# Landmark attention in four lanes: the lanes' spacing set from six rounds to five

## The edit

The four lanes of the attention start five rounds apart instead of six. The instructions, their number and the waits between them in each lane stay as they were; what changes is the order in which the lanes' instructions stand in each engine's queue. The second phase keeps its spacing.

```diff
-            interleave([(pe_nystrom(n), dve_nystrom(n), act_nystrom(n), pool_nystrom(n)) for n in range(min(LANES, n_seq))], 6)
+            interleave([(pe_nystrom(n), dve_nystrom(n), act_nystrom(n), pool_nystrom(n)) for n in range(min(LANES, n_seq))], 5)
```

## The program it belongs to

```python
def _iterative_inv(mat, n_iter=6):
    I = jnp.eye(mat.shape[-1], dtype=mat.dtype)
    K = mat
    V = K.swapaxes(-1, -2) / jnp.max(jnp.sum(K, axis=-2))
    for _ in range(n_iter):
        KV = jnp.matmul(K, V)
        V = jnp.matmul(0.25 * V, 13.0 * I - jnp.matmul(KV, 15.0 * I - jnp.matmul(KV, 7.0 * I - KV)))
    return V
...
kernel_1 = jax.nn.softmax(jnp.einsum('bhld,bhmd->bhlm', Q, K_lm), axis=-1)
kernel_2 = jax.nn.softmax(jnp.einsum('bhmd,bhnd->bhmn', Q_lm, K_lm), axis=-1)
kernel_3 = jax.nn.softmax(jnp.einsum('bhmd,bhld->bhml', Q_lm, K), axis=-1)
X = jnp.matmul(jnp.matmul(kernel_1, _iterative_inv(kernel_2)), jnp.matmul(kernel_3, V))
```

## The kernel as it stood

| | before |
|---|---|
| median of 3 runs | 3295.2 us (3294.69 to 3299.05) |
| profiled execution | 3292.4 us, span 3291.1 us |
| TensorE busy (PE) | 2789.5 us, 85% |
| VectorE busy (DVE) | 2132.8 us, 65% |
| ScalarE busy (ACT) | 1855.4 us, 56% |
| GpSimd busy (POOL) | 1265.5 us, 38% |

### One profiled run, no edit

How to read it: one execution, slowest core, us unless ns; L and a number is a source line. 1 busy time by engine, 2 the same in 40 slices (tenths; PEclk the granted TensorE clock), 3 DMA queues, 4 the chain that set the end, 5 groups by cost and what they waited for, 6 DMA issues and landing times.

```text
span 3291.1 us, 58740 instructions
## 1 busy us (share of the span) xinstructions
PE 2789.5 (85%) x21827; PEld 2204.7 (67%) x21827; DVE 2132.8 (65%) x6799; ACT 1855.4 (56%) x4759; POOL 1265.5 (38%) x1320
## 2 busy tenths in 40 slices
PE   4769999999999999996689876888768998589976
PEld 2348888888888888885367653667546675367754
DVE  4336666666666666664577676676776766766675
ACT  4644554454445544553467665676646766567664
POOL 2434443444334433442746105471044810357200
PEclk9999999999999999998789887998878999799996
DMA  1000000000000000001000000000000000000000
GB/s 30 1 1 1 1 1 1 1 1 1 1 1 1 1 1 1 1 1 61 13 1 1 1 3 10 3 1 1 1 10 4 1 1 1 10 4 1 1 1 7
DMA packets 18909, 15.83 MB, mean 5 GB/s; under 512 B 2880, under 2 KB 17344, under 8 KB 18624
## 3 DMA queue, kind: packets, MB, share of 16 engines
q1 hardware_dynamic: 18624, 12.07, 1.2%
HBM read 9.97 MB, written 2.10 MB: 4 GB/s over the span
## 4 chain that ended last, share of the span: by engine, by line
PE 29%; DVE 14%; ACT 5%; DMA 2%; POOL 1%; issue 1%; SPq 0%; DVEq 0%; POOLq 0%
PE psum L822 5%; DVE work L793 4%; PE psum L1221 3%; PE psum L1110 3%; PE psum L877 2%; PE psum L859 2%; PE psum L892 2%; PE psum L868 2%; PE psum L1230 2%; PE psum L1238 2%; ACT work L951 1%; PE psum L879 1%; DVE small L974 1%; PE psum L885 1%; DVE stream L734 1%
## 5 line engine op out<-in xcount | busy, mean ns | idle before, releaser
L626 POOL TENSOR_TENSOR a_turn<-a_turn,a_raw 128x544 f32<-128x544 f32 (+1 forms) x384 | 442.2, 1162 | 803.8 <-DVE a_raw L559 803.8
L410 PE MATMUL psum<-a_state 128*128 128x136 f32 x3072 | 412.3, 286 | 0.5 <-DVE a_state L565 0.5
L415 PE MATMUL psum<-a_raw 128*128 128x136 f32 x3072 | 405.8, 283 | 6.0 <-DVE a_raw L559 6.0
L415 PEld LDWEIGHTS psum<-a_raw 128*128 128x128 f32 x3072 | 373.7, 190 | 39.9 <-issue 28.1
L410 PEld LDWEIGHTS psum<-a_state 128*128 128x128 f32 x3072 | 379.8, 193 | 29.5 <-issue 28.5
L498 ACT ACTIVATE a_turn<-a_state 128x544 f32<-128x544 f32 (+1 forms) x320 | 181.4, 578 | 352.1 <-DVE a_state L565 350.5
L559 DVE SCALAR_TENSOR_TENSOR a_raw<-a_state,psum 128x544 f32<-128x544 f32 x384 | 275.2, 720 | 111.0 <-PE psum L410 106.6
L565 DVE SCALAR_TENSOR_TENSOR a_state<-psum,a_turn 128x544 f32<-128x544 f32 x320 | 230.0, 722 | 116.6 <-PE psum L415 67.3
L822 PE MATMUL psum<-b_wqkv,feat 128*128 128x512 f32 x384 | 218.6, 699 | 56.3 <-ACT work L908 50.3
L951 ACT ACTIVATE work<-work,small 128x128 f32<-128x128 f32 (+1 forms) x512 | 223.1, 510 | 36.5 <-DVE small L1009 35.7
L764 POOL TENSOR_TENSOR x<-x,stream 128x256 f32<-128x256 f32 x64 | 46.8, 732 | 484.9 <-DVE stream L734 484.9
(11 more groups left out here) (241 smaller groups left out, 6353.2 us busy)
## 6 DMA issues: line engine op xcount, KB each, us to landing
stream<-in_x SPq DMA_DIRECT2D x4, 512.0 KB, 6.4
x<-in_x SPq DMA_DIRECT2D x16, 128.0 KB, 2.1
out<-x SPq DMA_DIRECT2D x16, 128.0 KB, 1.8
b_wqkv<-in_b_wqkv SPq DMA_DIRECT2D x2, 768.0 KB, 5.0
f_w<-in_f_w SPq DMA_DIRECT2D x2, 341.0 KB, 5.7
b_rope<-in_b_rope SPq DMA_DIRECT2D x2, 256.0 KB, 4.3
b_wo<-in_b_wo SPq DMA_DIRECT2D x2, 256.0 KB, 5.6
d_w<-in_d_w SPq DMA_DIRECT2D x2, 256.0 KB, 3.3
```

The source lines that it names most:

```text
L410: mm = pe.matmul(out_of(j), st[:, j, 0:P], st[:, j, :], start=True, stop=True)
L415: mm = pe.matmul(out_of(j), diff[:, j, 0:P], diff[:, j, :], start=True, stop=True)
L626: pool.tensor_tensor(lin[:, :, columns], part[:, :, columns], diff[:, :, columns], ALU.subtract).then_inc(*did("pool.lin"))
```

## On the chip

New time over old: 0.9826, so faster.

The kernel with spacing 5 takes 3239.4 us (3235.0 to 3244.1, 4 runs) against 3296.0 us (3294.7 to 3299.1, 4 runs): ratio 0.9826, 95% interval 0.981 to 0.9841, or 57 us less. The profiled execution has a span of 3242.8 us (before: 3291.1); it is the slowest of its four, so the spans differ by 48 us only.

What follows compares the result with a forecast made beforehand. The prediction took the attention phase to be bound by TensorE, with only its waits to win. It summed 3295 - 22 - 5 + 12, about 3277 us, plus 2 for what it missed: 3279 us, range 3260 to 3302.

Steps and rivals of the forecast that it cites:

- the first wait: TensorE's 23.7 us of waits for GpSimd's masked copy of the next four heads, said to come from the six-round spacing.
- the second: TensorE's 18.6 us of waits for the masked copy of a new sequence, said to hang on an unchanged chain: 0.
- first term: Masked copy of the next four heads: at most one GpSimd subtraction of 1.3 us ahead, 22 us off the phase.
- The ramps: Start and end of the attention phase: three fewer rounds with few lanes, in which TensorE idles; 5 us off.
- thin rounds: Three of 24 rounds, two lanes feeding TensorE after doubled softmaxes: diff or state 0.25 us late, 12 us back.
- The rival to slower: Thin rounds after doubled softmaxes stall TensorE over 1 us each, 48 times, giving back about 55 us: 3323 us; slower 0.20.

## Looking back

### Why the prediction was right about the direction and the first wait, and wrong about the second

**The cause.** The kernel became 57 us faster (3296.0 to 3239.4 us) mainly because TensorE hardly waits any more for GpSimd's masked copies of the landmark rows: 48.5 us of waits became 10.6. Four lanes, each with a sequence of its own, take turns round by round in every engine's queue. With the lanes six rounds apart two of them are in the same half of an iteration, GpSimd has two subtractions of 1.3 us back to back, and the copy that a third lane's scores need comes behind them. Moving only the two copies (and the landmark sums ahead of one of them) one round earlier, with the lanes still six apart, took the kernel to 3250.8 us, ratio 0.9862 (0.9833 to 0.9891), that is 43 us. With lanes five apart and the copies early as well it took 3230.5 us, not the sum of the two gains: they remove the same wait.

**Direction and first term.** The prediction named this queue and forecast faster; that held. It took 22 us off for the copy between two groups of four heads. Moving that copy alone, with the lanes six apart, gave 26 us (3293.8 to 3268.0 us), so the mechanism and the size of the wait were about right. The reading that five apart leaves nearly nothing of it was not: behind one subtraction of 1.3 us the copy still comes 0.7 us late, in 12 waits instead of 36, and 8.2 of 23.7 us stayed.

**The step that failed.** "The wait at a new sequence hangs on a chain that the change leaves alone: 0". The chain is projection, two landmark sums on VectorE, masked copy on GpSimd, and its instructions are the same; but what stood in its way was the same queue. GpSimd's two subtractions are emitted ahead of this copy too. VectorE's sums ran beside them and were held until they ended; the second sum has a median of 1417 ns before and 284 ns after, the same operation on the same shape. The copy then began 0.2 us behind the subtractions. Whether the stretched sums or the copy's place in GpSimd's queue held it more can't be told: both let it go at the same time, and the moves below changed both. With lanes five apart the wait went from 24.8 us in 16 waits to 2.4 us in 2. With the lanes six apart, moving this copy and its sums as well as the first copy took the kernel from 3268.0 to 3250.8 us: 17 us for a term that the prediction put at nothing. The rows on VectorE and GpSimd around one such wait would have shown it: 0.8 and 1.4 us for 128 columns, where the two sums at the very start of the phase, with GpSimd idle, took 0.29 and 0.28.

The Trainium skill, "SBUF — State Buffer", section "SBUF: two separate sides", says that VectorE and GpSimd share a pair of ports as an exclusive lock, that whichever starts first holds it for a whole instruction, and that a VectorE operation with two SBUF inputs takes part in it against a GpSimd operation that reads SBUF. The trace agrees: the sums read two SBUF operands and end 0.15 us behind a GpSimd subtraction that began before them.

**A term that was missing.** Before, five stretches of 3.4 us at half the granted clock lay in the phase, each 1 to 2.5 us behind the end of a wait at a new sequence (1.55 us of idle each); they cost about 8.5 us by our estimate. The other eleven of the sixteen waits were followed by none. With only the copy between groups moved there were five again, one of them behind a 1.3 us wait for a third GpSimd copy; in the middle of the phase there were none in all profiles in which the waits at a new sequence were gone, with lanes five, six or seven apart. So waits and clock went together in the middle. Short waits of another kind can precede a drop as well: with both copies early and the lanes six apart, a stretch of 10 us at half clock near the end of the phase began 0.5 us behind a wait of 0.9 us. That the waits caused the five drops is the simplest reading, not shown: no run forced a drop by itself.

**The ramps.** 5 us were forecast; start and tail together became 15.3 us shorter. Some of that is waits of the same kind in the start (6.2 us of them before, 2.4 after). With both copies early and the lanes still six apart, the start alone was already 6.9 us shorter. What the three rounds fewer are worth was not isolated. Between the two kernels with both copies early, six and five apart, start and tail differ by 10.7 us, but the one at six had 20 us at half clock there, which can cost up to 10.

**What was paid back.** The prediction had 12 us back from thin rounds, in which only two lanes give TensorE work, as a diff or a state that comes late in VectorE's queue behind two maxima. Those rounds are there. The recorded waits rose by more, about 30 us: 18.8 for the state, 9.9 for ScalarE's copy of result rows, 1.4 for the diff. The 9.9 us are another queue's: that copy stands behind four exponentials that wait for a maximum. And not all of the 30 is loss. With the lanes five apart the score matmuls of two lanes stand side by side on different 32-row strips of the array and run interleaved, 1.49 instead of 1.93 us for a pair, and TensorE simply waits longer behind them. With the strips made the same by an edit that reads other heads' rows, which ends the overlap, the kernel took 3241.3 us, the same as 3239.4, and the three waits rose by 12.5 us only, 10.0 of them for the copied rows. So 13 us of the new waits in steady state are time that the overlap had freed and that nothing could use. That 12.5 meets the forecast 12 is luck: most of it lies in the queue that the forecast did not price.

The Trainium skill, "TensorE: Matmul & The Clock Gate", section "The mechanism" of part 3, says that a weight load overlaps with running matmuls only when it targets another row group. The two times above are in line with it: the overlap was there with different strips and gone with the same ones.

**The rival to slower** was that thin rounds stall TensorE over 1 us each, 48 times, which would have ended at 3323 us. At five the stalls came about as often but shorter: 50 waits for state, copied rows and diff, 0.74 us on average and 1.3 us at most, where there were 23 of 0.3 us before. At seven there were 48 waits of 0.75 us on a chain through ScalarE, and 3285.1 us. The name "odd distance" is therefore not what decides; which short chains fall into thin rounds does.

**The sum.** In steady state (39.2 us less) the waits for the copies fell by 30.4 us and all other recorded waits rose by 24.9. TensorE's busy time fell from 944.6 to 912.2 us: about 8.5 us of it is the clock, 13.4 the overlap, and some 10 us are not broken down; gaps too short to be listed make the last 1.3. So most of the new waits are set off by shorter matmul stretches, and what is left is about the size of the copies' waits and the clock. Against the forecast of 3277 us, before the 2 us that it added for what it missed, 38 us were missing: 17 are the copy at a new sequence as measured with the lanes six apart, clock included, 10 the ramps, and the rest stays open.

### What to carry to other kernels

Before an in-order queue's wait is called a fixed chain, compare the durations in it with the same operation elsewhere in the trace: an operation that takes three to five times its usual time may be waiting inside itself for another engine, as the landmark sums were here, and then a change of order can move it. When lanes are staggered, look at what each engine's queue holds ahead of the one small instruction that another engine needs next; moving that instruction can give most of what a new spacing gives (43 of 57 us here). A shorter matmul stretch in front of a round that another engine's chain bounds turned into a longer wait here and gave nothing (3239.4 against 3241.3 us).

### What the runs showed of the hardware

A VectorE addition of two 128x128 float32 operands in SBUF took 0.28 us alone and 0.8 to 1.4 us beside GpSimd subtractions of 1.3 us that had begun before it; it then ended 0.15 us after one of them. Where the subtraction began 0.03 or 0.23 us after the addition, the addition took 0.28 us again. Score matmuls with 32 rows on different strips overlap across lanes without any edit for it: sixteen of 256 columns in 1.49 us, against 1.93 us on the same strips. TensorE's granted clock fell to half for 3.4 us though the engine was busy in those stretches and had idled for only 1.55 us at a time shortly before; five of sixteen such waits were followed by a drop.
